# Edge layers of a graph kernel: picked one-hots written column block by column block

**Trace summary.** How to read it: one execution, slowest core, us unless ns; L and a number is a source line. 1 busy time by engine, 2 the same in 40 slices (tenths; PEclk the granted TensorE clock), 3 DMA queues, 4 the chain that set the end, 5 groups by cost and what they waited for, 6 DMA issues and landing times.

```text
span 1506.8 us, 49118 instructions
## 1 busy us (share of the span) xinstructions
PE 1217.7 (81%) x20221; PEld 1146.5 (76%) x20221; DVE 1069.6 (71%) x2491; ACT 243.9 (16%) x545; POOL 714.3 (47%) x674
## 2 busy tenths in 40 slices
PE   1089989868989888998479898999899339879898
PEld 0078889658879788888368888888788339879898
DVE  7699735559888988889328888788888684663322
ACT  0477541320000000000130000000000010000201
POOL 4400000037777777777547777777777540000000
PEclk9999989959999999999659999999999769999999
DMA  5300050014444444434223444444443440000000
GB/s 131 102 2 1 10 213 8 30 51 127 129 119 134 118 136 117 136 113 133 60 70 110 119 134 119 134 119 131 123 133 110 140 147 2 2 1 1 1 8 27
DMA packets 58800, 131.88 MB, mean 88 GB/s; under 512 B 16636, under 2 KB 19181, under 8 KB 57709
## 3 DMA queue, kind: packets, MB, share of 16 engines
q1 hardware_dynamic: 36860, 94.01, 18.3%
q0 software_dynamic: 21872, 36.91, 11.7%
HBM read 78.65 MB, written 52.21 MB: 87 GB/s over the span
## 4 chain that ended last, share of the span: by engine, by line
POOL 33%; PE 29%; issue 15%; DVE 11%; DMA 9%; ACT 1%; POOLq 1%; SPq 0%; DVEq 0%; ACTq 0%
POOL HL L442 31%; PE psall L616 17%; DMA HL<-y_d,idx_ring 7%; PE psall L652 4%; DVE X L1165 3%; DVE X L1164 3%; PE psall L683 2%; POOL A L442 2%; PE psall L633 2%; PE psall L547 1%; PE psall L687 1%; DVE G L920 1%; DMA A<-dst_rows,weights 1%; ACT XT L774 1%; PE psall L558 1%
## 5 line engine op out<-in xcount | busy, mean ns | idle before, releaser
L442 POOL DMA_INDIRECT HL<-y_d,idx_ring x572 | 622.1, 1088 | 226.3 <-issue 224.2
L683 PE MATMUL psall<-G,A 128*128 128x96 f16 x13000 | 617.9, 211 | 0.0
L683 PEld LDWEIGHTS psall<-G,A 128*128 128x128 f16 x13000 | 601.4, 101 | 10.9 <-issue 1.2
L967 DVE TENSOR_TENSOR A<-A 128x768 f16<-128x768 f16 (+3 forms) x837 | 566.9, 678 | 0.0
L986 DVE SCALAR_TENSOR_TENSOR A<-A,reset,psall 128x96 f32<-128x96 f32 x832 | 253.3, 304 | 117.8 <-PE psall L687 110.1
L616 PE MATMUL psall<-HL,A 128*128 128x192 f16 x3125 | 268.3, 250 | 56.1 <-DMA A<-lent_d 40.6
L616 PEld LDWEIGHTS psall<-HL,A 128*128 128x128 f16 x3125 | 266.7, 139 | 57.0 <-DMA A<-lent_d 40.9
L951 DVE TENSOR_REDUCE G<-psall 128x96 f32<-128x192 f32 x125 | 43.4, 356 | 163.8 <-PE psall L616 162.8
L687 PE MATMUL psall<-HL,A 128*128 128x288 f16 (+1 forms) x416 | 82.5, 280 | 85.1 <-DMA HL<-y_d,idx_ring 83.1
L801 ACT ACTIVATE idx_ring<-src_i 128x16 int32 (+1 forms) x54 | 11.5, 215 | 758.3 <-DMA HL<-y_d,idx_ring 758.3
L687 PEld LDWEIGHTS psall<-HL,A 128*128 128x128 f16 x416 | 26.3, 98 | 99.7 <-DMA HL<-y_d,idx_ring 98.0
(11 more groups left out here) (190 smaller groups left out, 695.7 us busy)
## 6 DMA issues: line engine op xcount, KB each, us to landing
run_d<-A SPq DMA_DIRECT2D x104, 384.0 KB
A<-in_src_t SPq DMA_DIRECT2D x54, 320.0 KB
A<-in_edge_attr SPq DMA_DIRECT2D x53, 256.0 KB
HL<-y_d,idx_ring POOLq DMA_INDIRECT x572
lent_d<-A SPq DMA_DIRECT2D x1, 6562.5 KB, 22.3
A<-lent_d SPq DMA_DIRECT2D x5, 1312.5 KB, 5.7
X<-in_x SPq DMA_DIRECT2D x2, 1200.0 KB, 6.1
y_d<-G SPq DMA_DIRECT2D x10, 240.0 KB, 2.0
```

Source lines behind the costliest of these rows:

```text
L442: return pool.indirect_dma_start(out=dest, out_offset=None, in_=table, in_offset=bass.IndirectOffsetOnAxis(ap=index, axis=0))
L683: pe.matmul(bank[q][:, i * D:(i + 1) * D], pick[:, a, j, :], parts[:, j, k, :], start=False, stop=False)
L967: return dve.tensor_tensor(pick[:, a, first:last, :], own_slot[:, z, a, :].unsqueeze(1).to_broadcast([P, last - first, P]), slot_id[:, fir ...
```

**Starting point.**

| what | value |
|---|---|
| time, median of 3 runs | 1506.28 us |
| the profiled execution: its own time / its span | 1508.66 us / 1506.8 us |
| busy in the span: TensorE, VectorE, GpSimd, ScalarE | 1217.7, 1069.6, 714.3, 243.9 us |
| chain of work that ended last: GpSimd / TensorE / issue / VectorE / DMA | 33% / 29% / 15% / 11% / 9% |
| stretch 860 to 1160 us (inside the second edge layer): TensorE, VectorE, GpSimd busy of 300 us | 269.91, 258.52, 234.49 us |
| granted TensorE clock in that stretch (1 is full speed) | 0.94 |
| distance of the longest gather pieces in the chain, one for each loop turn of two chunks (904.08, 934.86, 965.60 us) | 30.8 us |
| GpSimd's gathers in that stretch | 216, with idle time of 65.8 us before them, all "issue" |

**Task.**

```python
def _egnn_conv(x, src, dst, edge_attr, W_msg, W_edge, W_root, b):
    msg = x[src] @ W_msg + edge_attr @ W_edge
    agg = jax.ops.segment_max(msg, dst, num_segments=x.shape[0])
    agg = jnp.where(jnp.isneginf(agg), 0.0, agg)
    return agg + x @ W_root + b

h = jnp.maximum(_layernorm(x, axis=-1), 0.0)
c1 = jax.nn.leaky_relu(_egnn_conv(h, src, dst, edge_attr, W1_msg, W1_edge, W1_root, b1))
c2 = jax.nn.leaky_relu(_egnn_conv(c1, src, dst, edge_attr, W2_msg, W2_edge, W2_root, b2))
x = x + c2
```

**Change tried.** The one-hots of all 5 picked columns against one slot j are now written by one instruction: a comparison of 640 float16 elements with a constant, written as five runs of 128 into `pick[:, :, j, :]` (before: a comparison of two tensors, 768 to 1664 elements of one column, against the constant tensor `slot_id`, which is gone). TensorE goes through the picks of a chunk slot by slot, all five columns at each slot, signals after each slot (`s_free`), and takes all fetched rows at the end of the chunk. VectorE writes the one-hots of chunk c+2 during the scan of chunk c, each slot when TensorE has multiplied it for chunk c+1: 20 of the 25 between the 16 scan steps, 5 after them. The last two chunks of a layer are taken out of VectorE's loop.

```diff
--- before.py
+++ after.py
@@ -35,7 +35,8 @@
 FIRST_PICK = [sum(Q - f for f in FETCHES[:q]) for q in range(NQ + 1)]
 PICKED = [q * Q + i for q, f in enumerate(FETCHES) for i in range(f, Q)]
 SCANNED = 2 * CH
-LENT = 13125
+SLICES = 20
+LENT = 11525
 BIG = 3.0e38
 MAGIC = 1.5 * 2.0 ** 23
 PAIR = 4096.0
@@ -171,7 +172,6 @@
 
 
         pick = lent_columns(PICKS * J * P // 2).bitcast(F16).rearrange("p (a j e) -> p a j e", a=PICKS, j=J)
-        slot_id = lent_columns(J * P // 2).bitcast(F16).rearrange("p (j e) -> p j e", j=J)
         running = lent_columns(CH * D).rearrange("p (t d) -> p t d", d=D)
         own_slot = lent_columns(PICKS * P).bitcast(F16).rearrange("p (z a e) -> p z a e", z=2, a=PICKS)
         src_row = lent_columns(PICKS * P).bitcast(I32)
@@ -270,7 +270,8 @@
         s_part1 = sem("table_high_halves_ready")
         s_parts = sem("parts_ready")
         s_own = sem("own_slots_ready")
-        s_pick = sem("pick_ready")
+        s_pick = sem("pick_slices_ready")
+        s_free = sem("pick_slices_multiplied")
         s_cross = sem("crossing_ready")
         s_cross_d = sem("crossing_stored")
         s_agg = [sem(f"aggregates_found{g}") for g in range(NG)]
@@ -482,7 +483,6 @@
 
             pool.wait_ge(s_lent, 16)
             pool.wait_ge(s_hmm, 2 * J)
-            pool.iota(slot_id, [[1, J], [0, P]], base=0, channel_multiplier=0, allow_small_or_imprecise_dtypes=True)
             pool.iota(first_node, [[0, 1]], base=0, channel_multiplier=-J, allow_small_or_imprecise_dtypes=True)
             pool.tensor_copy(ident16, ident[:, :])
             pool.memset(all_ones, 1.0).then_inc(s_pickc, 1)
@@ -673,15 +673,16 @@
                                 mm = pe.matmul(bank[q][:, i * D:(i + 1) * D], attr[rows, i * P:(i + 1) * P],
                                                wattr[rows, 1, :], start=(i == 0), stop=False)
                         mm.then_inc(s_amul, 1)
+                        for j in range(J):
+                            pe.wait_ge(s_pick, it * (2 * J) + ((n * NCH + z) * J + j + 1))
+                            for a, t in enumerate(PICKED):
+                                q, i = divmod(t, Q)
+                                for k in range(2):
+                                    mm = pe.matmul(bank[q][:, i * D:(i + 1) * D], pick[:, a, j, :], parts[:, j, k, :],
+                                                   start=False, stop=False)
+                            mm.then_inc(s_free, 1)
                         for q in range(NQ):
                             f = FETCHES[q]
-                            for i in range(f, Q):
-                                a = FIRST_PICK[q] + i - f
-                                pe.wait_ge(s_pick, it * (2 * PICKS) + ((n * NCH + z) * PICKS + a + 1))
-                                for j in range(J):
-                                    for k in range(2):
-                                        pe.matmul(bank[q][:, i * D:(i + 1) * D], pick[:, a, j, :], parts[:, j, k, :],
-                                                  start=False, stop=False)
                             pe.wait_ge(s_gat[z][q], it * (16 * f) + 16 * f * (n * (NCH // 2) + 1))
                             for k in range(2):
                                 mm = pe.matmul(bank[q][:, 0:f * D], ident16,
@@ -794,7 +795,7 @@
                             act.wait_ge(s_gat[z][q], it * (16 * f) + 16 * f * (n * (NCH // 2) + 1))
                         index(z, bass.ds(it * (2 * CH) + (z + 2) * CH, CH))
 
-                        act.wait_ge(s_pick, it * (2 * PICKS) + PICKS * (n * NCH + z + 1))
+                        act.wait_ge(s_pick, it * (2 * J) + J * (n * NCH + z + 1))
                         own(z, it * 32 + 16 * (n * NCH + z + 3))
 
             def index(z, columns):
@@ -962,40 +963,50 @@
                     block_step(b).then_inc(s_dep, 1)
                 dve.wait_ge(s_dep, group_done(k, g))
 
-            def one_hots(z, a, first, last):
-
-                return dve.tensor_tensor(
-                    pick[:, a, first:last, :],
-                    own_slot[:, z, a, :].unsqueeze(1).to_broadcast([P, last - first, P]),
-                    slot_id[:, first:last, :], ALU.is_equal)
+            def one_hots(z, j):
+
+                return dve.tensor_scalar(pick[:, :, j, :], own_slot[:, z, :, :], float(j), None,
+                                         ALU.is_equal).then_inc(s_pick, 1)
+
+            def scan_step(n, it, z, t):
+                q, i = divmod(t, Q)
+                dve.wait_ge(s_scan, it * (2 * CH) + (SCANNED + n * T + z * CH + t))
+                dve.scalar_tensor_tensor(running[:, t, :], running[:, (t - 1) % CH, :],
+                                         reset[:, bass.ds(it * (2 * CH) + z * CH + t, 1)],
+                                         PS[4 * z + q][:, i * D:(i + 1) * D], ALU.add, ALU.max).then_inc(s_scan, 1)
+
+            def chunk(n, it, z, ahead):
+
+
+                slices = range(J) if ahead else []
+                if ahead:
+                    dve.wait_ge(s_own, it * 2 + (n * NCH + z + 3))
+                for t in range(CH):
+                    if t % Q == 0:
+                        q = t // Q
+                        dve.wait_ge(s_msg, it * (2 * NQ) + (n * NCH * NQ + (z + 2) * NQ + q + 1))
+                        if q % 2 == 0:
+
+                            dve.wait_ge(s_run[q // 2], it * 32 + 16 * (n * NCH + z + 1))
+                    scan_step(n, it, z, t)
+                    for j in slices[t * SLICES // CH:(t + 1) * SLICES // CH]:
+                        dve.wait_ge(s_free, it * (2 * J) + ((n * NCH + z + 1) * J + j + 1))
+                        one_hots(z, j)
+                for j in slices[SLICES:]:
+                    dve.wait_ge(s_free, it * (2 * J) + ((n * NCH + z + 1) * J + j + 1))
+                    one_hots(z, j)
 
             def edges(n, finish):
                 v(dve.memset(running[:, CH - 1, :], -BIG))
-                with dve.Fori(0, NCH // 2) as it:
+                dve.wait_ge(s_own, n * NCH + 2)
+                for j in range(J):
+                    dve.wait_ge(s_free, n * NCH * J + j + 1)
+                    one_hots(1, j)
+                with dve.Fori(0, NCH // 2 - 1) as it:
                     for z in range(2):
-                        for q in range(NQ):
-                            dve.wait_ge(s_msg, it * (2 * NQ) + (n * NCH * NQ + (z + 2) * NQ + q + 1))
-                            if q % 2 == 0:
-
-                                dve.wait_ge(s_run[q // 2], it * 32 + 16 * (n * NCH + z + 1))
-                            bank = PS[4 * z + q]
-                            for i in range(Q):
-                                t = q * Q + i
-
-                                dve.wait_ge(s_scan, it * (2 * CH) + (SCANNED + n * T + z * CH + t))
-                                dve.scalar_tensor_tensor(running[:, t, :], running[:, (t - 1) % CH, :],
-                                                         reset[:, bass.ds(it * (2 * CH) + z * CH + t, 1)],
-                                                         bank[:, i * D:(i + 1) * D],
-                                                         ALU.add, ALU.max
-                                                         ).then_inc(s_scan, 1)
-
-                                if q == 0 and i == 0:
-                                    dve.wait_ge(s_own, it * 2 + (n * NCH + z + 2))
-                                k = Q - FETCHES[q]
-                                a, part = FIRST_PICK[q] + i * k // Q, i % (Q // k)
-                                piece = one_hots(1 - z, a, part * J * k // Q, (part + 1) * J * k // Q)
-                                if part == Q // k - 1:
-                                    piece.then_inc(s_pick, 1)
+                        chunk(n, it, z, True)
+                chunk(n, NCH // 2 - 1, 0, n == 0)
+                chunk(n, NCH // 2 - 1, 1, False)
 
                 dve.wait_ge(s_scan, SCANNED + (n + 1) * T)
                 v(dve.memset(carry_scan[:, 0:1], -BIG))
@@ -1277,8 +1288,8 @@
 
 
             dve.wait_ge(s_own, 1)
-            for a in range(PICKS):
-                one_hots(0, a, 0, J).then_inc(s_pick, 1)
+            for j in range(J):
+                one_hots(0, j)
 
             def layer1_middle(g):
                 leaky(group(H, g), g).then_inc(s_din, 1)
```

**Estimate beforehand.** GpSimd's gathers were taken to bound the edge layers: 15.3 us a chunk falling to 14.3 with waits, over 52 chunks a 52 us gain, less 2 or 3 us at layer ends. Forecast 1457 us, between 1430 and 1495.

**After the run.** The edit cost 8.6% of the run time.

The changed kernel takes 1639.18 us (median of 4 runs, 1634.51 to 1642.57) against 1509.04 us for the kernel before (median of 4 runs): ratio 1.0861, 95% interval 1.0821 to 1.0902. It is 8.6% slower, by 130 us. The profiled execution has a span of 1638.0 us.

A forecast was written before the change was run, and what follows sets the result against it.

The forecast's parts named there:

- the step that priced waits: Edge layers: TensorE needs fetched rows only at the end, VectorE keeps a chunk of lead; added wait some 0.1 us.
- the forecast's sum: Whole kernel: 52 x (15.3 - 14.3) = 52 us gained, less 2 or 3 us for each layer's last scan; about 1457 us.
- GpSimd as the limit before: Edge layers: GpSimd's gathers set the pace, 11 in 15.3 us a chunk; TensorE is busy about 13.7 us.
- The delay of gathers by comparisons: Edge layers: gathers starting under a one-hot comparison wait for its end; 0.15 us a gather before, 0.045 us after.
- the same rule: Gather delay goes with the squares of comparison durations: 7.75 us^2 a chunk before, 2.4 after.
- the likeliest case: One-hot comparisons: a constant takes one input away, doubling the rate; 640 elements take about 0.31 us.
- the other case of the forecast: One-hot comparisons take at most 0.50 us; 15.0 us a chunk, kernel about 1495 us.
- The strongest rival: Edge layers: fast one-input comparisons hold up gathers at any point; 17.1 us a chunk, about 1600 us; chance of slower 0.12.

**Why the prediction was wrong.**

The forecast was a gain of 52 us (1457 us); the kernel lost 130 us (1509.04 to 1639.18).

**The main cause is a circle through SyncE's queue.** With one-hots written a chunk further ahead, the scan of chunk c waits for `own_slot` of chunk c+2 (the source slots that the one-hots are compared with; ScalarE writes them from rows that SyncE loads). SyncE issues the loads behind it in program order, after the second store of the chunk before, and that store waits for the end of that chunk's scan. So one turn is: scan with comparisons 10.8 us, then from the last step to the next first step 6.7 us (store and attribute issues 1.3 us, source rows 4.1 us, `own_slot` 0.8 us, the start of the scan 0.4 us): 17.5 us. The profile has 18.0 us a chunk in the first edge layer and 17.7 in the second (17.65 between 960 and 1260 us), in place of 15.3. From its first to its last scan step the two layers take 456 and 449 us, in place of 396 and 397: 112 of the 130 us. The other 19 lie at the starts of the layers (below). With that further wait alone put into the kernel before, it took 1740.56 us in place of 1510.5 (the kernel before, run beside it). With the source-row and the attribute loads moved ahead of the stores and all of the change kept, it took 1430.76 us.

**There were two circles, and either was enough to keep the kernel slower than before.** The attribute load stands behind the same store; TensorE needs it for chunk c+1 before it can release the first slot of one-hots, and the scan of chunk c stops between its steps for that release. With the source rows alone moved ahead the kernel still took 1604.99 us, with the attributes alone 1616.21 us; gains of 34 and 23 us, against 208 us for both.

**The step that failed** is the step that priced waits: that TensorE needs the fetched rows only at the end and VectorE keeps a chunk of lead, so that neither adds a wait but for some 0.1 us. Measured were 2.4 to 2.7 us more a chunk, where the forecast had 1.0 us less. A lead was counted as slack for the engine that reads the one-hots (TensorE), and it is; it was not counted as a tighter date for what they are written from. The timeline of SyncE in the kernel before shows the slack that the change used up:

```profile
849.08 0.35 SPq L385 DMA_DIRECT2D run_d<-A  x1
850.00 0.35 SPq L359 DMA_DIRECT2D A<-in_edge_attr  x1
850.61 0.35 SPq L363 DMA_DIRECT2D A<-in_src_t  x1
```

Those source rows, issued at 850.61, went into `own_slot` only at 861.45, once the gathers had landed that ScalarE waits for first; with the 4.1 us that such a load takes in the kernel after, they lay ready for over 6 us, and the one-hots from them were written in the next scan, not in that one. The attributes issued at 850.00 were used by TensorE at 861.48. In the changed kernel both are used as soon as they land. The prediction had costed GpSimd, TensorE and VectorE a chunk at a time, each by its own work, and never followed one chunk's load from its issue to its use.

**The same tighter date costs once more at the start of each layer.** The very first scan now waits for `own_slot` of the third chunk too, and in ScalarE's program that stands behind a wait for all fetched rows of the first chunk. In the first layer it is written from 337.05 to 337.88 us, about when VectorE is through with the one-hots of the second chunk (9.92 us from 328.77), and the first scan step is at 338.61, where it was at 330.69 before. In the second layer the first scan step waits for `own_slot` outright, and the pause between the two layers' scans is 73.7 us in place of 62.8. These 8 and 11 us are the rest of the 130; the forecast's sum had no term for them. Moving the loads does not give them back (first scan step at 340.99), and the further wait alone is enough for them (341.41).

**GpSimd as the limit before: right.** The forecast said that GpSimd, not TensorE, sets the pace, and its gathers followed each other with issue alone between them. With both loads moved ahead of the stores, a chunk takes 13.7 us, which is 11 gathers at 0.944 us and 0.305 us of issue (11 x 1.249 = 13.7).

**The delay of gathers by comparisons: right in kind, and too small a gain was put on it.** The forecast took 0.15 us of delay a gather before, let it go with the squares of the comparisons' durations, and kept 0.045 us of it (0.11 us by the same rule with the comparisons at their measured 0.48 us). Measured was none, 944 ns on average over all 572. In the edge layers a gather was delayed only by a comparison of two tensors, so the rule did not apply to the new one. That makes 52 x (15.3 - 13.7) = 83 us to be had, and 1510.5 - 1430.8 = 80 us were measured once the loads were moved. That the two are so near is in part luck: by the profiles the layers take 98 us less from first to last scan step (the last scan of each, without comparisons between its steps, takes 5.8 us), and 21 us go at their starts.

**The comparison with a constant: 0.48 us, not the 0.31 us of the likeliest case.** Taking one input away did not change the rate at all: the 0.53 ns an element and 0.14 us an instruction of the two-tensor comparisons before give 0.48 us for 640 elements. It stays inside the other case of the forecast (0.50 us), and it is not the cause: in the kernel of 1430.76 us it is the same, 480 ns. But VectorE is busy 98% of the layers there, so it would stand in the way of the next gain on GpSimd's side.

**The strongest rival, a lockout of GpSimd by one-input comparisons: right in the sign of the result, wrong in its mechanism.** It had a fast one-input comparison hold up a gather at any point, and priced the kernel at about 1600 us, near the measured time, but gathers got shorter, not longer (944 ns in place of 1088). The agreement of the two numbers is an accident.

**What to carry to other kernels.**

When a producer is moved further ahead, move everything that it reads ahead as well: for each of its inputs find the issue of the load, what stands before it in the same in-order queue, and what that waits for; if it is a store that waits for the producer's own engine, the lead has closed a circle whose length, latencies and all, is the new time of a turn. And price the start: the first turn waits for what the lead needs as well (here 8 and 11 us, once a layer). Loads for later chunks belong ahead of stores that wait for the present one. A wait that is removed alone may bring little because a second circle of like length runs beside it: here the two moves brought 34 and 23 us alone and 208 together.

**What the runs showed of the hardware.**

- A gather issued by GpSimd is held up by a VectorE comparison of two SBUF tensors that was running when it began, and not by one of a tensor with a constant. Between 800 and 1190 us of the kernel before, 162 gathers began at least 0.04 us after a two-tensor comparison did and at least 0.12 us before its end. All took 1.02 us or more, up to 1.79, and ended 0.80 to 0.83 us after the comparison did. A comparison that began 0.12 us or more after the gather did cost it nothing (0.94 or 0.95 us). With starts within 0.03 us of each other it went either way, first in the kernel before, then in the kernel before with the further wait:

```profile
904.08 0.94 POOL L442 DMA_INDIRECT HL<-y_d,idx_ring  x1 [0.30 <-issue]
904.11 1.03 DVE L967 TENSOR_TENSOR A<-A 128x1664 f16<-128x1664 f16 x1
```

```profile
1001.55 1.80 POOL L442 DMA_INDIRECT HL<-y_d,idx_ring  x1 [0.30 <-issue]
1001.58 0.95 DVE L967 TENSOR_TENSOR A<-A 128x1536 f16<-128x1536 f16 x1
```

  In the changed kernel 266 gathers began so under a comparison with a constant, or under a row of such comparisons, and none took over 1.00 us. Here one begins in the middle of two comparisons in a row and takes 0.94 us all the same:

```profile
997.44 0.88 DVE L968 TENSOR_SCALAR A<-A 128x640 f16<-128x640 f16 x2
997.99 0.94 POOL L443 DMA_INDIRECT HL<-y_d,idx_ring  x1 [0.30 <-issue]
```

  The Trainium skill (SBUF — State Buffer, section "SBUF: two separate sides") says that GpSimd and VectorE share a port pair, and that a VectorE instruction with two SBUF inputs and a GpSimd instruction that reads SBUF lock each other out of it, the first to start keeping it for its whole duration. The rows agree with it for gathers that come second. They do not for comparisons that come second: the one at 859.94, begun 0.12 us after a gather of 0.94 us, took 1.01 us, where such comparisons take 1.02 on average.
- The float16 comparison of 640 elements with a constant, whose source lies in one stretch and which is written as five runs of 128, takes 478 ns. The comparisons of two tensors before (549 ns for 768 elements, 956 ns for 1536) have 0.53 ns an element and 0.14 us an instruction, which is 0.48 us for 640: the same rate, with one input less. In a row each further comparison takes 0.39 us. The Trainium skill (Vector Engine (DVE) Microarchitecture Reference, section "5.1 Performance modes — why throughput varies by op and dtype") asks, for the modes in which one tensor is read through both ports, for an even outermost count, or an odd one that is the same in source and destination, and gives two-tensor instructions only the mode that packs two 16-bit values into each read. Five runs against one stretch would leave the constant comparison in that mode as well. That fits the equal rate and the gathers left alone. An even number of runs was not tried, so it stays an explanation that was only argued.
- TensorE's granted clock is lower where it waits. It was 0.94 in the edge layer before (860 to 1160 us), 0.89 after (960 to 1260 us), where TensorE waits some 3 us a chunk for attributes, and 1.00 with both loads moved (770 to 1100 us). Behind the wait of 3.22 us that ends at 992.32 us in the changed kernel the 32 attribute matmuls take 2.04 us, at a granted clock of 0.50, which is the lower level, 1.2 GHz; where it does not fall they take 1.15 us. Not every wait brings it down: with the source rows alone moved, the matmuls behind a wait of 2.34 us took 1.15 us. Where it is down it makes a turn of the circle over the attributes 0.9 us longer.
